# Two-layer AdaLN FFN with a routed mixture of experts: row and activation turns moved from TensorE to DMA transposes, and one routed tile fewer

### What does this kernel compute?

```python
x = x + L0_ffn(L0_cond(x, cond))          # 2 x 1024 tokens of 256; FFN width 1024
h = L1_cond(x, ...)                       # gated linear recurrence over the sequence
out = swiglu(h, shared_gate_up, shared_down)          # inner width I = 938
top_p, sel = top_k(softmax(h @ gate_weight.T), 2)     # 8 experts, 2 chosen for each token
cw = sum(top_p / sum(top_p) * one_hot(sel, 8))
for e in range(8):
    out = out + cw[..., e:e+1] * swiglu(h, experts_gate_up[e], experts_down[e])
x = x + out

def swiglu(x, gate_up, down):
    g, u = split(x @ gate_up.T, 2)
    return (silu(g) * u) @ down.T
```

### Which lines change?

The rows are turned by a DMA transpose from the table (from SBUF for the shared tiles) straight into one of two f16 buffers, and only the four scalars of each row are still loaded as they are. ScalarE writes the high half of the scaled activation as f16 without a turn, VectorE the low half, into one of two buffers, and a second DMA transpose on the same queue turns both halves together (128 x 1,920 f16). TensorE keeps the matmuls alone; the gate product gets two pairs of PSUM banks. The low half of tile k is now made in the pass of tile k, ahead of its weight work. The late experts (2 to 7) are loaded from ScalarE's queue. The result rows have a ring of two instead of five, and there are 39 routed tiles instead of 40.

```diff
-JT = TOPK * TOK // P + E
+JT = TOPK * TOK // P + E - 1
 KT = T + JT
 RING = 5
-
-ROUTED = (T - 1) // RING
-LAST = (KT - 1) // RING
-assert 1 + ROUTED * RING == T and 1 + LAST * RING == KT
+YR = 2
...
+        meta = sb("meta", [P, RING, ROW - D])
...
-        xT = sb("xT", [P, 2, DC, P], F16)
+        dst = sb("dst", [P, KT], I32)
+        xT = sb("xT", [P, 2, 2 * DC, P], F16)
...
-        hn = sb("hn", [P, IC * P])
-        h_T = sb("h_T", [P, 2, IC, P], F16)
-        yb = sb("yb", [P, RING, D])
-        idx = sb("idx", [P, RING], U32)
+        hs = sb("hs", [P, 2, HS + REST + REST % 2], F16)
+        h_T = sb("h_T", [P, 2, 2 * IC - 1, P], F16)
+        yb = sb("yb", [P, YR, D])
+        idx = sb("idx", [P, YR], U32)
...
-            sp.wait_ge(hid_ready, BATCH * DC)
-            load_late(2)
-            load_late(3)
-            sp.wait_ge(sent, 16 * TOPK * T)
-            sp.wait_ge(blank_out, 16)
-            for j in range(RING):
-                load_x(j, j)
...
+            def turn_x(k):
+
+                if k >= 2:
+                    sp.wait_ge(u_done, k - 1)
+                if k < T:
+                    sp.wait_ge(rows_ready, k + 1)
+                    src = rows[:, k, 0:D].bitcast(F16)
+                else:
+                    j = k - T
+                    if j >= RING:
+                        sp.wait_ge(meta_ready, k - RING + 1)
+                    sp.dma_start(meta[:, j % RING, :], moved[j * P:(j + 1) * P, D:ROW]).then_inc(meta_in[j % RING], 16)
+                    src = moved[j * P:(j + 1) * P, 0:D].bitcast(F16)
+                sp.dma_start_transpose(xT[:, k % 2], src).then_inc(xT_in[k % 2], 16)
+
+            def turn_h(k):
+
+                sp.wait_ge(hs_low, k + 1)
+                if k >= 2:
+                    sp.wait_ge(d_done, k - 1)
+                sp.dma_start_transpose(h_T[:, k % 2], hs[:, k % 2, 0:HS]).then_inc(hT_in[k % 2], 16)
+
+            turn_x(0)
+            for k in range(KT):
+                if k + 1 == T:
+                    sp.wait_ge(sent, 16 * TOPK * T)
+                    sp.wait_ge(blank_out, 16)
+                if k + 1 < KT:
+                    turn_x(k + 1)
+                if k >= 1:
+                    turn_h(k - 1)
+            turn_h(KT - 1)
...
+            def load_late(e):
+
+                if e >= FIRST_LATE + 2:
+                    act.wait_ge(ld_late[e % 2], 16 * ((e - FIRST_LATE) // 2))
+                nc.scalar.dma_start(W[:, raw(e):raw(e) + EW], experts[e]).then_inc(ld_late[e % 2], 16)
+
+            def high_h(k, par, turned=None):
+
+                act.wait_ge(h_step, k * 2 + 2)
+                if turned is not None:
+                    act.wait_ge(hT_in[par], turned)
+                at = IC * P
+                A(hs[:, par, at:at + I], h, ACT.Copy, scale=h_inv[:, 2:3]).then_inc(hs_high, 1)
+                A(hs[:, par, I:I + 2 * REST].rearrange("p (q n) -> p q n", q=2),
+                  h[:, I - REST:I].unsqueeze(1).to_broadcast([P, 2, REST]), ACT.Copy, scale=h_inv[:, 2:3])\
+                    .then_inc(hs_high, 1)
 
             def drain_y(i, u):
                 act.wait_ge(d_done, i + 1)
                 act.wait_ge(yscale_ready, i + 1)
                 A(yb[:, u, :], bank(6, 0, D), ACT.Copy, scale=y_scale[:, bass.ds(i, 1)]).then_inc(y_ready, 1)
...
-            def drain_x(k):
-                act.wait_ge(xT_raw, k + 1)
-                A(xT[:].rearrange("p s c t -> p (s c t)"), bank(7, 0, D).bitcast(F16), ACT.Copy).then_inc(xT_ready, 1)
-
-            def high_h(k):
-                act.wait_ge(t_done, k + 1)
-                A(h_T[:, 0].rearrange("p c t -> p (c t)"), ps[:, 4 * BANK:6 * BANK], ACT.Copy).then_inc(hT_high, 1)
-
-            def norm_h(k):
-                act.wait_ge(h_step, k * 2 + 2)
-                A(hn[:, 0:I], h, ACT.Copy, scale=h_inv[:, 2:3])
-
-                A(hn[:, I:I + 2 * REST].rearrange("p (q n) -> p q n", q=2),
-                  h[:, I - REST:I].unsqueeze(1).to_broadcast([P, 2, REST]), ACT.Copy, scale=h_inv[:, 2:3])\
-                    .then_inc(hn_ready, 1)
...
-                drain_x(k + 1)
+                silu_of(k, k % 2, k == 0)
                 sum_h(k)
+                if k == 0:
+                    act.wait_ge(consts, CONSTS)
+                high_h(k, k % 2, 16 * (k // 2) if k >= 2 else None)
                 if k >= 2:
-                    if k >= 2 + RING:
-                        act.wait_ge(added, (k + 1 - RING) * 16 + 16)
-                    drain_y(k - 2, (k - 2) % RING)
+                    if k >= 2 + YR:
+                        act.wait_ge(added, (k + 1 - YR) * 16)
+                    drain_y(k - 2, (k - 2) % YR)
+                if k == 7:
+                    act.wait_ge(hid_ready, BATCH * DC)
+                    load_late(2)
+                if k == 10:
+                    load_late(3)
...
+            def routed(q, u):
+                k = tile_at(q, u)
+                silu_of(k, u % 2)
+                sum_h(k)
+                high_h(k, u % 2, (pair_at(q, u - 2) + 1) * 16)
+                act.wait_ge(added, (tile_at(q, u) + (1 - YR)) * 16)
+                drain_y(tile_at(q, u - 2), u % YR)
+
+            for u in range(LOOP):
+                routed(0, u)
+                if u == 1:
+                    act.wait_ge(xT_in[(T - 1) % 2], 16 * (T // 2))
+                    act.wait_ge(owner_ready, 1)
+                    load_late(4)
+                if u == 3:
+                    load_late(5)
+                if u == 5:
+                    act.wait_ge(d_done, T)
+                    load_late(6)
+                if u == 8:
+                    load_late(7)
...
                 if not first:
-                    dve.wait_ge(hn_ready, k)
+                    dve.wait_ge(hs_high, k * 2)
+                    dve.wait_ge(hs_low, k)
                 V.tensor_tensor(h.rearrange("p (b n) -> p b n", b=2), silu, up_ps, ALU.mult).then_inc(h_ready, 1)
...
-            def low_h(k):
-                dve.wait_ge(hT_high, k + 1)
-                n = (IC - 1) * P
-                V.tensor_tensor(h_T[:, 1, 0:IC - 1].rearrange("p c t -> p (c t)"), ps[:, 4 * BANK:4 * BANK + n],
-                                h_T[:, 0, 0:IC - 1].rearrange("p c t -> p (c t)"), ALU.subtract)
-
-                V.scalar_tensor_tensor(h_T[:, 1, IC - 1], h_T[:, 0, IC - 1], sel_h[:, 0:1],
-                                       ps[:, 4 * BANK + n:6 * BANK], ALU.mult, ALU.add).then_inc(hT_low, 1)
+                V.tensor_tensor(gup_inv[:, one], meta[:, u, 0:1], winv[:, 0, bass.ds(v, 1)], ALU.mult)
+                V.tensor_tensor(out_wgt[:, one], meta[:, u, WGT - D:WGT - D + 1], winv[:, 1, bass.ds(v, 1)], ALU.mult)
+                V.tensor_copy(dst[:, one], meta[:, u, DST - D:DST - D + 1].bitcast(I32)).then_inc(meta_ready, 1)
+
+            def low_h(k, par):
+                dve.wait_ge(hs_high, k * 2 + 2)
+                V.scalar_tensor_tensor(hs[:, par, 0:I], h, h_inv[:, 2:3], hs[:, par, IC * P:IC * P + I], ALU.mult,
+                                       ALU.subtract)\
+                    .then_inc(hs_low, 1)
...
                 h_scales(k)
+                low_h(k, k % 2)
                 if k == LOGITS:
...
-                if k >= 1:
-                    low_h(k - 1)
...
-                        h_scales(k)
-                        if splits:
-                            weight_step(e, u, 1)
-                        low_h(q * RING + u)
-                        if splits:
-                            weight_step(e, u, 2)
-            low_h(KT - 1)
...
+                if splits:
+                    if step == 0:
+                        dve.wait_ge(ld_late[half], (q + 1) * 16)
+                    weight_step(e, step, 0)
+                h_scales(k)
+                low_h(k, u % 2)
+                if splits:
+                    weight_step(e, step, 1)
+                    weight_step(e, step, 2)
...
-            def turn_x(row, loaded):
-                pe.wait_ge(*loaded)
-                halves = row[:, 0:D].bitcast(F16)
-                to = bank(7, 0, D).bitcast(F16)
-                for q in range(2 * DC):
-                    ins = nc.tensor.transpose(to[:, q * P:(q + 1) * P], halves[:, q * P:(q + 1) * P], ident_h[:])
-                ins.then_inc(xT_raw, 1)
...
+                pe.wait_ge(*turned)
                 if not first:
-                    pe.wait_ge(silu_ready, k)
-                product(0, at).then_inc(g_done, 1)
-
-            def up(k, at, first=False):
+                    pe.wait_ge(silu_ready, k - 1)
...
-            def turn_h(i, first=False):
-                pe.wait_ge(hn_ready, i + 1)
-                if not first:
-                    pe.wait_ge(hT_low, i)
-                for c in range(IC):
-                    ins = nc.tensor.transpose(bank(4, c * P, P), hn[:, c * P:(c + 1) * P], ident[:])
-                ins.then_inc(t_done, 1)
...
+            def routed(q, u, at):
+                k = tile_at(q, u)
+                slot = slot_of_tile(k)
```

(249 more changed lines are left out.)

12 lines of the change are left out of this document (removed).

### Where does the old version spend its time?

The page is one execution under the profiler, slowest core; times in us unless marked ns, Lnnn a source line. Parts: engine busy times, 40 slices in busy tenths (PEclk is TensorE's granted clock), DMA queues, the critical chain, the costliest instruction groups (busy, mean ns, idle before and its releaser), DMA issues.

```text
span 711.0 us, 12837 instructions
## 1 busy us (share of the span) xinstructions
PE 625.3 (88%) x3790; PEld 393.6 (55%) x3791; DVE 531.0 (75%) x1057; ACT 398.3 (56%) x593; POOL 217.8 (31%) x237
## 2 busy tenths in 40 slices
PE   5696989928997698799299999999999999999985
PEld 2342434406564565466166666666666666666653
DVE  2898988698798969889257979787887978633340
ACT  2698924411663254556065666666666666666661
POOL 2060004931267301477613222222222222211221
PEclk9898999975999689999599999999999999999997
DMA  8980023100001541122582634211121121111111
GB/s 292 369 285 0 1 90 123 45 30 1 1 1 15 179 179 15 46 91 69 153 316 46 205 72 155 37 30 30 30 37 30 30 37 30 30 30 30 15 15 23
DMA packets 26556, 57.09 MB, mean 80 GB/s; under 512 B 3072, under 2 KB 22784, under 8 KB 25120
## 3 DMA queue, kind: packets, MB, share of 16 engines
q1 hardware_dynamic: 16864, 45.01, 17.9%
q0 software_dynamic: 9664, 11.74, 10.5%
HBM read 37.45 MB, written 19.29 MB: 80 GB/s over the span
## 4 chain that ended last, share of the span: by engine, by line
PE 55%; DVE 20%; POOL 10%; issue 7%; DMA 5%; ACT 2%; POOLq 0%; DVEq 0%; SPq 0%; ACTq 0%
PE ps L1287 26%; PE ps L1310 13%; PE ps L1321 5%; POOL moved_rows L552 5%; PE ps L1210 4%; DMA out_rows<-yb,idx 4%; PE ps L1184 2%; PE ps L1261 2%; DVE weight_slots L912 2%; DVE weight_slots L829 2%; DVE weight_slots L901 2%; DVE h_T L1088 1%; DVE weight_slots L920 1%; DVE weight_slots L825 1%; DVE work L1065 1%
## 5 line engine op out<-in xcount | busy, mean ns | idle before, releaser
L1287 PE MATMUL ps<-weight_slots,xT 128*128 (+1 forms) x1344 | 281.8, 365 | 4.8 <-ACT xT L658 2.4
L1287 PEld LDWEIGHTS ps<-weight_slots,xT 128*128 128x128 f16 x1344 | 131.4, 98 | 135.9 <-issue 6.1
L524 POOL DMA_INDIRECT out_rows<-yb,idx x56 | 94.3, 1683 | 310.0 <-ACT yb L654 230.8
L1310 PE MATMUL ps<-weight_slots,h_T 128*128 (+1 forms) x1176 | 146.2, 282 | 16.2 <-DVE h_T L1091 16.2
L1310 PEld LDWEIGHTS ps<-weight_slots,h_T 128*128 128x128 f16 x1176 | 115.8, 101 | 34.9 <-DVE h_T L1091 11.2
L1065 DVE TENSOR_TENSOR work<-work,ps 128x938 f32<-128x938 f32 x56 | 63.0, 1124 | 62.7 <-PE ps L1287 59.0
L649 ACT ACTIVATE work<-work 128x938 f32<-128x938 f32 x56 | 55.2, 986 | 61.4 <-DVE work L1065 61.4
L1088 DVE TENSOR_TENSOR h_T<-ps,h_T 128x896 f16<-128x896 f32 x56 | 60.8, 1085 | 28.6 <-ACT h_T L662 27.5
L658 ACT ACTIVATE xT<-ps 128x512 f16<-128x512 f16 x57 | 34.0, 597 | 81.7 <-PE ps L1278 79.7
L851 DVE SCALAR_TENSOR_TENSOR weight_slots<-weight_slots,wscale (+2 forms) x63 | 65.2, 1037 | 11.0 <-POOL weight_slots L501 4.3
L662 ACT ACTIVATE h_T<-ps 128x1024 f16<-128x1024 f32 x56 | 57.3, 1023 | 19.0 <-PE ps L1321 18.0
(11 more groups left out here) (193 smaller groups left out, 713.3 us busy)
## 6 DMA issues: line engine op xcount, KB each, us to landing
weight_slots<-in_experts SPq DMA_DIRECT2D x9, 2900.0 KB, 10.6
moved_rows<-weight_slots SPq DMA_DIRECT2D x1, 5330.0 KB, 30.3
xin<-moved_rows SPq DMA_DIRECT2D x41, 130.0 KB, 2.1
weight_slots<-in_x_t SPq DMA_DIRECT2D x4, 512.0 KB, 7.3
out_rows<-work SPq DMA_DIRECT2D x16, 128.0 KB, 1.8
weight_slots<-in_w_in_t SPq DMA_DIRECT2D x1, 1024.0 KB, 10.4
weight_slots<-in_w_out SPq DMA_DIRECT2D x1, 1024.0 KB, 11.0
out_rows<-yb,idx POOLq DMA_INDIRECT x56, 3.8
```

Of the source, the lines that this page charges most:

```text
L524: G.indirect_dma_start(out, bass.IndirectOffsetOnAxis(ap=idx[:, u:u + 1], axis=0), yb[:, u, :], None, compute_op=ALU.add).then_inc(added, 16)
L1287: ins = M(bank(2 * which + b, 0, HALF), xT[:, part, c, :], Wh[:, bass.ds(at + (a + low * I + b * HALF), HALF)], start=(c == 0 and part == ...
L1310: M(bank(6, 0, D), h_T[:, part, c, :], Wh[:, bass.ds(at + (a + low * DU), D)], start=(c == 0 and part == 0 and low == 0), stop=False)
```

### How long did it take before?

| | |
|---|---|
| median of 3 executions | 710.95 us (708.7 to 712.11) |
| profiled execution, its own time | 712.73 us |
| span of its trace | 711.0 us |
| TensorE busy | 625.3 us (88%) |
| VectorE busy | 531.0 us (75%) |
| ScalarE busy | 398.3 us (56%) |
| GpSimd busy | 217.8 us (31%) |
| mean granted TensorE clock | 0.938 |
| DMA, mean over the span | 80 GB/s |

### Faster or slower?

Run time went up by 0.95%.

The changed kernel takes 717.94 us (716.91 to 719.6) against 711.27 us: a ratio of 1.0095, interval 1.0063 to 1.0128. It is slower by about 7 us, with one tile less and without the turns of rows and activations on TensorE. The profiled execution took 716.91 us, and its span is 715.0 us.

What follows compares the result with a forecast made beforehand. TensorE, never idle in the routed stretch, was taken as the bound, with VectorE at 8.1 us a split tile after the change. Gains of 22 us and costs of 12 us gave 711 - 22 + 12 = 701 us, range 672 to 785.

Steps and rivals of the forecast that it cites:

- TensorE is freed of 1.1 us a tile: Routed tiles: taking the turns of row and activations from TensorE saves about 1.1 us net, leaving 7.2 us a tile.
- VectorE gets a new wait of 1.2 us a tile for ScalarE's two copies: Low halves right behind the same tile's scales need both ScalarE high copies, 1.07 and 0.35 us: some 1.2 us idle.
- VectorE then needs 6.9 + 1.2 = 8.1 us, so the split tiles gain 4 us: In 30 of 39 routed tiles, while late experts are split, VectorE gives back nearly all the gain; perhaps 4 us remain.
- The shared tiles lose 10 us: In the shared tiles VectorE is already fuller, 54 of 60 us, so the new wait costs about 10 us.
- A tile less and cheaper last tiles, 18 us: The last nine routed tiles, without weight work, gain 1.1 us each, 10 us; the dropped tile gives 8 us.
- A longer end, 2 us: The longer final turn was to cost 2 us.
- The strongest way to a slower kernel: Turned transfers hold the queue 10 us a tile; 39 tiles pay 1.7 us each, about 780 us; slower overall given 0.38.

### Why was the prediction wrong?

The forecast was 701 us, a gain of 10 us, and the change cost 7 us: 717.9 us against 711.3 us. The main cause is the place of the low-half pass on VectorE. It moved directly behind the scales of the same tile, ahead of the weight work, and so waits for two high copies of ScalarE in each tile: 37.8 us in the 30 routed tiles that also split an expert, where before 29.1 us of waiting for TensorE stood. With the weight work put back in front of the low half in the routed tiles alone, this wait fell to 1.3 us and the kernel took 693.6 and 701.1 us in the two executions that can be compared (712.2 and 713.7 us in the others). The clearest pair has the loads of the late experts cut into quarters: with the weight work in front it took 691.7 us (ratio 0.9747 to the kernel before), with the low half in front 717.1 us.

- **TensorE is freed of 1.1 us a tile: right.** Tiles without weight work fell from 8.3 to 7.2 us.
- **VectorE gets a new wait of 1.2 us a tile for ScalarE's two copies: right.** The trace has 30 waits of 1.26 us on average.
- **VectorE then needs 6.9 + 1.2 = 8.1 us, so the split tiles gain 4 us: this step failed.** 6.9 us was VectorE's busy time divided by the tiles, and the sum put all its other idle time at nothing. The trace before has 207.6 us of busy time and 42.9 us of idle time in the 250.5 us of these tiles. Only 29.1 us of the idle time are waits for TensorE; the other 13.8 us, or 0.46 us a tile, are short gaps, most of them between VectorE's own instructions. So its need was 250.5 less 29.1 us over 30 tiles, 7.4 us, and with 1.26 us of new waiting that already makes 8.6 us, no gain on 8.35 us. The trace after has 6.83 us busy, 1.26 us waiting for ScalarE and 0.67 us of other idle time a tile, together 8.76 us. The other idle time grew by 6.4 us in the 30 tiles; among its waits are 3.6 us behind the weight work's own last instruction and 3.2 us in front of the scalars of the next row. So the split tiles lost 12.4 us instead of gaining 4 us, and this one term was off by 16.4 us. The two profiled executions differ by 4.0 us in span, 14 us from the forecast gain of 10 us; all other terms together came out 2.4 us better than forecast.
- **The shared tiles lose 10 us: right in sum, by two errors.** They lost 18.5 us up to tile 15, and 6.6 us came back, since the first routed tile waits for scattered rows anyway: TensorE's wait for them fell from 14.8 to 8.5 us. Up to tile 9 the loss was 10.4 us; with the low half moved behind other work it was 3.7 us there. The 8.1 us from tile 9 to 15 were not isolated. VectorE's wait for ScalarE is not the whole of it: with the low half moved it fell there from 7.7 to 1.3 us, and the stretch still took 61.1 us. TensorE waits there 8.3 us for one turned activation, held up while an expert loads, and 5.6 us for ScalarE's drain of results. With the loads in quarters no turn was held up so long, the wait for the drain was 13.2 us, and the stretch took 60.4 us. ScalarE in turn waits for GpSimd's additions to land, 4.9 us and with quarters 6.7 us, which may come from the ring of two rows; no run had a longer ring.
- **A tile less and cheaper last tiles, 18 us: right**, -18.2 us in the trace, and with 40 tiles the kernel took 6.7 us more. **A longer end, 2 us: wrong in sign**, it was 3.1 us shorter.
- **The strongest way to a slower kernel was put down to DMA transposes that hold their queue for 10 us a tile: wrong mechanism.** The two land in 3.3 and 4.6 us; some 5 us had been estimated for both, but they stay within the slack. The outcome came by VectorE, where the prediction had the right wait and 0.66 us too little of everything around it. While experts are loaded the turns do get held up, but in the changed kernel cutting the loads into quarters changed nothing (717.1 against 717.9 us).

### What carries over to other kernels?

When the fullest engine is relieved, the next one sets the pace, and its need for a tile is the period less its waits for other engines, not its busy time: here 7.4 us against 6.9 us. The difference of 0.46 us a tile, before any new wait, is more than the gain of 0.13 us that was forecast (4 us in 30 tiles). Before moving an instruction forward, look at who makes its input and what work filled that time; here one exchange of two steps on VectorE was worth 25 us. A relieved engine also shows the next limit: when VectorE no longer waited for ScalarE, it waited 16 us for TensorE's products in the 30 tiles, and the executions with whole expert loads ranged over 20 us, those with quarters over 5 us. That the loads held up the turns in the longer ones is likely, but not shown.

### What did the runs show of the hardware?

A DMA transpose of 128 x 1,920 f16 from SBUF to SBUF took 1.6 us to issue and landed in 4.6 us, one of 128 x 512 from DRAM in 3.3 us. The Trainium skill, "VectorE: DVE Perf Modes", section "The three transpose paths", gives 1,309 ns for one 128 x 128 block by DMA; fifteen blocks at that price would be, as an estimate, 20 us, and the trace does not agree with such a product, with 4.6 us for the fifteen.

Behind three of the four plain loads of 2,900 KB that the other queue carried in the routed tiles of the changed kernel, the issue of a transpose took 5.9 to 6.6 us instead of 1.6 us, and in another run once 15.1 us; with loads of 725 KB the longest there was 4.9 us. The Trainium skill, "DMA: Bandwidth & Descriptors", section "Rules for kernel authors", says that a transpose next to ordinary DMAs needs nothing. This is said where it treats corrupted data; for the time, these runs show otherwise.

GpSimd's additions to DRAM landed in 5.5 us instead of 3.8 us once the turns were on the DMA engines, and packets under 512 B rose from 3,072 to 145,296. No run isolates which of the two, or what else, made the additions slower.
